# First of four layers: plain fp32 products on masked tiles in place of three products of rounded halves

## The chip, the cores and the metric

The kernel runs on one core of a Trainium2 chip. The core has TensorE (matrix products into PSUM), VectorE, ScalarE and GpSimd (element-wise work), and SyncE, whose queue here issues the transfers. Each engine works through its own queue in order, and they meet only at semaphores. The metric is the device time of one execution in microseconds; less is better.

## The reference, cut to what matters

Four small layers follow one another on 32 samples of 32 tokens, 128 features each. The change touches only the first. There every sample has an expert of eight, chosen by its id, with its own two weight matrices of 128x512 and 512x128:

```python
Wi_b = Wi[expert_idx]; Wo_b = Wo[expert_idx]          # per sample, fp32
h = gelu(einsum('bsh,bhi->bsi', x, Wi_b) + bi_b, approximate=False)
o = einsum('bsi,bih->bsh', h, Wo_b) + bo_b
r = o + x                                             # then layer norm over the features
y = (r - mean) * rsqrt(var + 1e-12) * gamma_b + beta_b
```

The second layer rotates pairs of features, the third is a mixture of eight experts with a router (in the code: `moe_up`, `moe_down`), the fourth is attention with a feed-forward part.

## The kernel before, in words

The 1024 tokens are taken as T = 8 tiles of 128. A tile holds J = 4 samples of 32 tokens, which may want four different experts. The product for a tile therefore runs once per sample j with that sample's expert: the stationary operand is the transposed tile with all but the 32 columns of sample j set to zero (the "masked tile", `xm_*`; for the down projection `hm_*`), the moving operand is the expert's weights, found by an address in a register (`bass.ds(e, F)`), and the four results add up in one PSUM bank. A first product with a one-hot matrix and `table` adds the biases.

To hold nearly fp32 precision with the rounded format `F32R`, every operand is kept as two rounded halves, and `product` takes three of the four partial products:

```python
def product(out, w_hi, w_lo, m_hi, m_lo, start, stop):
    mm(out, w_hi, m_hi, start, False)
    mm(out, w_hi, m_lo, False, False)
    return mm(out, w_lo, m_hi, False, stop)
```

The halves are made on the chip. The weights Wi (2 MB) and Wo (2 MB) come in four transfers each into `stage` and `stage_wo`. ScalarE rounds a part to its high half (`wi_part`, `wo_part`), and VectorE or GpSimd subtracts that from the original for the low half (`wi_lo`, `wo_hl`). VectorE splits the masked inputs (`masked_x`), and in each tile ScalarE writes `hm_hi` from PSUM and VectorE `hm_lo` (`masked_h_lo`). The down projection `l0_down` multiplies `hm_hi` with both halves of Wo side by side (256 columns) and `hm_lo` with the high half (128 columns), so its two result halves stand side by side too, and `residual` on VectorE adds them.

The order of TensorE's work is written out by hand: after small setup products (rotation, the style network `hyp`, the time embedding) come `l0_up(0)`, and then for each tile t: `l0_turn(t)` (four transposes of the gelu output), `l0_up(t+1)`, from t = 2 one transpose for the third layer (`l2_turn`), and `l0_down(t)`. The third layer's stream of `moe_up` and `moe_down` follows; its weights w1 pass through `stage` as well, and w2 goes to where `stage_wo` lies, so both transfers wait in SyncE's queue for the splits.

Of the kernel before, what the change touches and what calls it, by code (L numbers as in the profile page):

```python
# [88 lines left out]
def build(nc, x_tm_d, x_t_d, ids_d, early_d, late_d, tables_d, wi_d, wo_d, w1_d, w2_d, fside_d, mask_d, out_d):  # L89
    ctx = ExitStack()  # L90
    with ctx:
# [49 lines left out]
        gel = sb("gel", [P, 2, F])  # L141
        region_d = [free[0]]
# [27 lines left out]
        stage_wo = sb("stage_wo", [P, 4, 1024], at=list(region_e))  # L170
# [105 lines left out]
        wi_lo_ready, wo_lo_dve = sem("wi_lo_ready"), sem("wo_lo_dve")  # L276
        xm_ready, hm_lo_ready, o_read, var_ready = sem("xm_ready"), sem("hm_lo_ready"), sem("o_read"), sem("var_ready")
# [15 lines left out]
        wi_hi_ready, wo_hi_ready, w1_hi_ready = sem("wi_hi_ready"), sem("wo_hi_ready"), sem("w1_hi_ready")  # L293
        gel_ready, hm_hi_ready, h_ready, sq_ready = sem("gel_ready"), sem("hm_hi_ready"), sem("h_ready"), sem("sq_ready")
# [5 lines left out]
        zeroed, wo_lo_ready, w1_lo_ready = sem("zeroed"), sem("wo_lo_ready"), sem("w1_lo_ready")  # L300
        rstd_ready, srstd_ready, pool_link, bias_ready = sem("rstd_ready"), sem("srstd_ready"), sem("pool_link"), sem("bias_ready")
        sub_ready, v_zeroed = sem("sub_ready"), sem("v_zeroed")
        of_sample_ready, wi_lo_pool = sem("of_sample_ready"), sem("wi_lo_pool")
# [27 lines left out]
        @block.sync  # L331
        def _(sp):
            sp.dma_start(ids[:, :], ids_d).then_inc(d_ids, 16)
            sp.dma_start(early[:, :], early_d).then_inc(d_early, 16)
            for k in range(4):
                sp.dma_start(stage[:, k, :], wi_d[:, k * 1024:(k + 1) * 1024]).then_inc(d_wi[k], 16)
                if k == 0:
                    sp.dma_start(x_t[:, :], x_t_d).then_inc(d_xt, 16)
                if k == 2:
                    sp.dma_start(table_raw[:, :], tables_d).then_inc(d_table, 16)  # L340
            for k in range(4):
                sp.dma_start(stage_wo[:, k, :], wo_d[:, k * 1024:(k + 1) * 1024]).then_inc(d_wo[k], 16)
            sp.dma_start(rows_tm[:, :, :], x_tm_d).then_inc(d_xtm, 16)
            for k in range(4):
                sp.wait_ge(wi_lo_pool if k == 1 else wi_lo_ready, (1, 1, 2, 3)[k])
                sp.dma_start(stage[:, k, :], w1_d[:, k * 1024:(k + 1) * 1024]).then_inc(d_w1[k], 16)
            sp.wait_ge(wo_lo_ready, 2)
            sp.wait_ge(wo_lo_dve, 2)
            sp.dma_start(w2[:, :], w2_d).then_inc(d_w2, 16)
            sp.wait_ge(o_done, T)  # L350
            sp.dma_start(mask[:, :], mask_d).then_inc(d_mask, 16)
            sp.dma_start(bias[:, :, :, :, :], fside_d).then_inc(d_bias, 16)
            sp.dma_start(late[:, :], late_d).then_inc(d_late, 16)
            for hv in range(2):
                sp.wait_ge(out_ready, hv + 1)
                sp.dma_start(out_d[:, hv * 4:hv * 4 + 4, :], out_tm[:, hv * 4:hv * 4 + 4, :]).then_inc(d_out, 16)
            sp.wait_ge(d_out, 32)

        @block.gpsimd
        def _(pool):  # L360
            def link(ins):
# [7 lines left out]
            pool.memset(xm_hi[:, :, :].bitcast(F32), 0.0).then_inc(zeroed, 1)  # L369
            pool.memset(xm_lo[:, :, :].bitcast(F32), 0.0).then_inc(zeroed, 1)  # L370
# [7 lines left out]
            pool.wait_ge(wi_hi_ready, 2)  # L378
            pool.tensor_tensor(wi_lo[:, 1024:2048], stage[:, 1, :], wi_hi[:, 1024:2048].bitcast(F32), ALU.subtract)\
                .then_inc(wi_lo_pool, 1)  # L380
            for k in (1, 3):
                w = slice(k * E, (k + 1) * E)
                pool.wait_ge(wo_hi_ready, k + 1)
                pool.tensor_tensor(wo_hl[:, w, 1, :], by_tile(stage_wo[:, k, :]), wo_hl[:, w, 0, :].bitcast(F32),
                                   ALU.subtract).then_inc(wo_lo_ready, 1)
# [83 lines left out]
        def _(act):  # L469
            def wi_part(k):  # L470
                w = slice(k * 1024, (k + 1) * 1024)
                act.wait_ge(d_wi[k], 16)
                act.activation(wi_hi[:, w], stage[:, k, :], ACT.Copy).then_inc(wi_hi_ready, 1)

            def wo_part(k):
                act.wait_ge(d_wo[k], 16)
                act.activation(wo_hl[:, k * E:(k + 1) * E, 0, :], by_tile(stage_wo[:, k, :]), ACT.Copy)\
                    .then_inc(wo_hi_ready, 1)

# [6 lines left out]
            wi_part(0)  # L486
            act.wait_ge(hyp_done, 1)
            act.activation(hyp[0:64, 0, :], b7[0:64, 0:32], ACT.Copy).then_inc(hyp_ready, 1)
            wi_part(1)
            act.wait_ge(hyp_done, 2)  # L490
            act.activation(hyp[:, 1, :], b7[:, 32:64], ACT.Relu, bias=col("hyp_b1")).then_inc(hyp_ready, 1)
            wi_part(2)
            act.wait_ge(hyp_done, 3)
            act.activation(hyp[:, 2, :], b7[:, 64:96], ACT.Identity, bias=col("hyp_b2")).then_inc(hyp_ready, 1)
            wi_part(3)
# [4 lines left out]
            for k in range(4):  # L500
                wo_part(k)
# [114 lines left out]
            for t in range(T):  # L616
                if t == 0:
                    act.wait_ge(zeroed, 4)
# [77 lines left out]
        def _(dve):  # L696
# [53 lines left out]
            def masked_h_lo(t):  # L750
                dve.wait_ge(hm_hi_ready, t + 1)
                dve.tensor_tensor(diag(hm_lo[:, :, :]), by_chunk(bank[T_BANK[t % 2]][:, :]),
                                  diag(hm_hi[:, :, :].bitcast(F32)), ALU.subtract).then_inc(hm_lo_ready, 1)
# [7 lines left out]
            dve.wait_ge(zeroed, 2)  # L761
            masked_x(0)
            masked_x(1)
            for k in (0, 2, 3):

                w = slice(k * 1024, (k + 1) * 1024)
                dve.wait_ge(wi_hi_ready, k + 1)
                dve.tensor_tensor(wi_lo[:, w], stage[:, k, :], wi_hi[:, w].bitcast(F32), ALU.subtract)\
                    .then_inc(wi_lo_ready, 1)
            table_halves()  # L770
            for k in (0, 2):

                w = slice(k * E, (k + 1) * E)
                dve.wait_ge(wo_hi_ready, k + 1)
                dve.tensor_tensor(wo_hl[:, w, 1, :], by_tile(stage_wo[:, k, :]), wo_hl[:, w, 0, :].bitcast(F32),
                                  ALU.subtract).then_inc(wo_lo_dve, 1)
# [19 lines left out]
            def residual(t):  # L796
# [4 lines left out]
                link(dve.tensor_tensor(row[:, :], row[:, :], o[:, D:2 * D], ALU.add))  # L801
# [101 lines left out]
            dve.wait_ge(zeroed, 4)  # L903
# [3 lines left out]
            masked_h_lo(0)  # L907
# [5 lines left out]
            for t in range(1, T):  # L913
                masked_h_lo(t)
# [242 lines left out]
        def _(pe):  # L1157
# [47 lines left out]
            def l0_up(t):  # L1205

                pe.wait_ge(xm_ready, t + 1)
                if t == 0:
                    pe.wait_ge(onehot_ready, 1)
                    pe.wait_ge(table_ready, 1)  # L1210
                    pe.wait_ge(wi_lo_ready, 3)
                    pe.wait_ge(wi_lo_pool, 1)
# [13 lines left out]
            def l0_turn(t):  # L1226
                pe.wait_ge(gel_ready, t + 1)
                if t >= 2:
                    pe.wait_ge(hm_lo_ready, t - 1)
# [4 lines left out]
            def l0_down(t):  # L1234
# [19 lines left out]
            wo_flat = wo_hl[:, :, :, :].rearrange("p c h d -> p (c h d)")  # L1254
# [172 lines left out]
            pe.wait_ge(zeroed, 4)  # L1427
# [181 lines left out]
```

## Time and profile before

| | |
|---|---|
| three timed runs | 296.93, 300.23, 305.77 us; median 300.23 |
| the profiled execution: its span, the one time its page gives | 297.5 us |
| TensorE matmul busy | 262.5 us, 88% of the span |
| VectorE / ScalarE / GpSimd busy | 171.5 / 121.4 / 76.4 us |
| mean granted TensorE clock | 0.931 of full speed |
| first layer's up projection of tile 0 starts | 22.50 us |
| third layer's first large product | 92.69 us |

The span runs from the first to the last instruction of the profiled execution. The timed runs are other executions; they lie 8.8 us apart. In the rows below, times are microseconds from the span's start unless a column says ns. PE is TensorE; a plain fp32 matrix product leaves two PE records, a rounded one leaves one.

### The profile page before, as it was taken

To read this page: it belongs to the slowest core of one execution; us is meant where nothing else is said; L and a number is where in the kernel's file an instruction comes from. 1 tells how busy PE (TensorE), PEld (TensorE's weight loads), DVE (VectorE), ACT (ScalarE), POOL (GpSimd) and SP (SyncE) were. 2 spreads that over 40 slices of the span, in tenths; PEclk is the share of its full clock that TensorE was granted. 3 is DMA by queue.
4 is the path that set the end of the run, shared out by engine and by line. 5 is a ranking of instruction groups with operands and counts; after the bars stand their busy time and mean duration, and the time that the engine had idled before them with its cause. 6 is when DMAs were issued, how large, how long until landed. Compare 5 with 4: busy or idle time off the path is not lost.

```text
span 297.5 us, 4085 instructions
## 1 busy us (share of the span) xinstructions
PE 262.5 (88%) x1354; PEld 178.4 (60%) x1354; DVE 171.5 (58%) x412; ACT 121.4 (41%) x207; POOL 76.4 (26%) x84
## 2 busy tenths in 40 slices
PE   0188999999989999999999699979999778976995
PEld 0176888888878555565545455536566365864574
DVE  3989257667664765377213834513556688677720
ACT  1395553312114545545444226780333206440531
POOL 6437015554251121593000600000321210122100
PEclk9999999999999999999999969996899979555999
DMA  6993700000004600000000000000000000000010
GB/s 223 388 372 125 284 1 2 0 2 0 3 0 172 272 0 0 1 2 0 0 0 0 2 0 2 0 0 0 2 0 0 2 0 2 0 1 2 0 37 35
DMA packets 3237, 14.39 MB, mean 48 GB/s; under 512 B 490, under 2 KB 618, under 8 KB 2834
## 3 DMA queue, kind: packets, MB, share of 16 engines
q1 hardware_dynamic: 3218, 14.14, 12.9%
q8 instruction: 12, 0.20, 0.3%
q14 instruction: 7, 0.06, 0.1%
HBM read 13.61 MB, written 0.52 MB: 48 GB/s over the span
## 4 chain that ended last, share of the span: by engine, by line
PE 80%; DVE 11%; ACT 3%; issue 3%; DMA 1%; POOL 0%; SPq 0%; DVEq 0%; ACTq 0%
PE bank L1159 76%; DVE nrm_tm L959 2%; DVE recip L1026 2%; DVE words L715 1%; DMA early<-in_early 1%; PE bank L1231 1%; ACT vb L591 1%; PE bank L1322 1%; DVE stat L949 1%; PE bank L1398 1%; DVE ctx_t L981 1%; DVE y_gated L941 0%; DVE rows_tm L966 0%; DVE h_t L944 0%; ACT L483 0%
## 5 line engine op out<-in xcount | busy, mean ns | idle before, releaser
L555 ACT ACTIVATE relu_r<-bank,early 128x512 f32<-128x512 f32 x64 | 43.7, 687 | 73.0 <-PE bank L1159 72.9
L1159 PE MATMUL bank<-relu_r,w 128*128 128x512 f32 x128 | 69.5, 628 | 0.0
L1159 PE MATMUL bank<-hf_hi,w_hi 128*128 128x512 f32 x64 | 45.1, 705 | 0.0
L1159 PE MATMUL bank<-wo_hl,hm_hi 128*128 x128 | 30.8, 338 | 0.0
L390 POOL TENSOR_SCALAR veps<-stat 128x1 f32<-128x1 f32 (+1 forms) x20 | 4.4, 220 | 101.9 <-DVE stat L788 56.1
L1159 PEld LDWEIGHTS bank<-relu_r,w 128*128 128x128 f32 x128 | 23.4, 194 | 10.0 <-issue 5.1
L941 DVE TENSOR_TENSOR y_gated<-bank,gate_w 128x512 f32<-128x512 f32 x16 | 11.0, 688 | 30.7 <-ACT gate_w L567 26.3
L1159 PE MATMUL bank<-wo_hl,hm_lo 128*128 x128 | 28.5, 222 | 0.0
L438 POOL TENSOR_TENSOR sc<-sc,smax 128x512 f32<-128x512 f32 x8 | 8.4, 1047 | 78.0 <-DVE smax L1017 78.0
L1159 PEld LDWEIGHTS bank<-kx,qx 64*128 64x128 f32 x128 | 19.1, 255 | 12.7 <-issue 10.5
L1159 PE MATMUL bank<-hf_lo,w_hi 128*128 128x512 f32 x64 | 26.0, 406 | 0.0
L1159 PE MATMUL bank<-hf_hi,w_lo 128*128 128x512 f32 x64 | 25.9, 405 | 0.0
L1159 PEld LDWEIGHTS bank<-wo_hl,hm_hi 128*128 128x128 f32 x128 | 24.1, 188 | 2.0 <-issue 2.0
L1159 PEld LDWEIGHTS bank<-wo_hl,hm_lo 128*128 128x128 f32 x128 | 24.5, 191 | 0.0
L1159 PE MATMUL bank<-kx,qx 64*128 64x64 f32 x128 | 20.4, 336 | 3.8 <-ACT vb L591 2.3
L1159 PEld LDWEIGHTS bank<-hf_hi,w_hi 128*128 128x128 f32 x64 | 12.5, 195 | 13.0 <-issue 12.4
L1159 PEld LDWEIGHTS bank<-hf_lo,w_hi 128*128 128x128 f32 x64 | 12.6, 197 | 10.4 <-issue 10.3
L1009 DVE SCALAR_TENSOR_TENSOR sc<-bank,bias 128x256 f32<-128x256 f32 x16 | 6.6, 419 | 17.2 <-PE bank L1159 17.0
L1159 PEld LDWEIGHTS bank<-hf_hi,w_lo 128*128 128x128 f32 x64 | 12.4, 194 | 3.0
L391 POOL TENSOR_TENSOR rstd<-veps,minus_half 128x1 f32<-128x1 f32 (+1 forms) x20 | 13.7, 684 | 1.7
L1159 PE MATMUL bank<-wi_hi,xm_hi 128*128 x32 | 14.1, 439 | 0.0
L622 ACT ACTIVATE hm_hi<-bank 128x512 fp32r<-128x512 f32 x8 | 4.8, 594 | 21.9 <-PE bank L1231 21.9
(201 smaller groups left out, 478.1 us busy)
## 6 DMA issues: line engine op xcount, KB each, us to landing
stage<-in_wi SPq DMA_DIRECT2D x4, 512.0 KB, 7.7
stage_wo<-in_wo SPq DMA_DIRECT2D x4, 512.0 KB, 11.3
stage<-in_w SPq DMA_DIRECT2D x4, 512.0 KB, 4.8
w<-in_w SPq DMA_DIRECT2D x1, 2048.0 KB, 7.9
bias<-in_fside SPq DMA_DIRECT2D x1, 2048.0 KB, 8.3
late<-in_late SPq DMA_DIRECT2D x1, 1026.0 KB, 10.8
early<-in_early SPq DMA_DIRECT2D x1, 669.0 KB, 3.8
x_t<-in_x_t SPq DMA_DIRECT2D x1, 512.0 KB, 6.5
```

The source lines that it names most:

```text
L390: link(pool.tensor_scalar(shifted[:, 0:n], in_, eps, None, ALU.add))
L391: pool.tensor_tensor(out, shifted[:, 0:n], minus_half[:, 0:n], ALU.pow).then_inc(ready, 1)
L438: pool.tensor_tensor(a, a, per_sample(smax[:, n, :]), ALU.subtract).then_inc(sub_ready, 1)
L555: act.activation(relu_r[:, q % SLOTS, :], bank[HID_BANK[q % 3]][:, :], ACT.Relu, bias=col("exp_b1", e * C + c)).then_inc(relu_ready, 1)
L591: act.activation(out[:, j, :, :, f], ps[S * j:S * (j + 1), :, :, f], ACT.Copy).then_inc(v_ready, 1)
L622: act.activation(diag(hm_hi[:, :, :]), by_chunk(bank[T_BANK[t % 2]][:, :]), ACT.Copy)\
L715: dve.tensor_copy(words[:, :], words_f[:, :]).then_inc(words_ready, 1)
L941: then(dve.tensor_tensor(y_gated[:, :], bank[Y_BANK[hv][e % 2]][:, :], gate_w[:, :], ALU.mult), gated, n + 1)
L959: dve.tensor_scalar(nrm_tm[:, 4 * (n % 2) + i, :], rows[:, i, :], stat4[:, i, 6:7], rstd4[:, i:i + 1], ALU.subtract, ALU.mult).then_inc(nr ...
L1009: dve.scalar_tensor_tensor(a, ps[:, :, 0, :], SCALE, b, ALU.mult, ALU.add).then_inc(score_added, 1)
L1026: dve.reciprocal(recip[:, c], bank[SUM_BANK[hv]][:, c]).then_inc(recip_ready, 1)
L1159: return pe.matmul(out, lhsT, rhs, start=start, stop=stop)
```

## The change

Wi and Wo are loaded straight to `wi` and `wo` in plain fp32, and the splits are gone from ScalarE, VectorE and GpSimd, as are the waits of SyncE's queue for them. The transfers of x and the tables are issued ahead of Wi. The masked tiles are plain fp32 too (`xm`, `hm`, the latter now double buffered), so `masked_x` is a copy alone and `masked_h_lo` is gone. `l0_up` runs one fp32 product of 512 columns per sample in place of three rounded ones, `l0_down` one fp32 product of 128 columns per sample and chunk in place of two rounded ones of 256 and 128. `residual` adds one half only. The products with `table` stay as they are. The other layers are untouched.

```diff
         region_a = [free[0]]
-        wi_hi = sb("wi_hi", [P, E * F], F32R)
-        wi_lo = sb("wi_lo", [P, E * F], F32R)
-        region_b = [free[0]]
-        wo_hl = sb("wo_hl", [P, E * C, 2, P], F32R)
+        wi = sb("wi", [P, E * F])
+        region_b = [region_a[0] + 8 * E * F]
+        wo = sb("wo", [P, E * F])
+        free[0] = region_b[0] + 8 * E * F
         region_c = [free[0]]
-        xm_hi = sb("xm_hi", [P, 2, J * MASKED], F32R)
-        xm_lo = sb("xm_lo", [P, 2, J * MASKED], F32R)
-        hm_hi = sb("hm_hi", [P, C, J * MASKED], F32R)
-        hm_lo = sb("hm_lo", [P, C, J * MASKED], F32R)
+        xm = sb("xm", [P, 2, J * MASKED])
+        hm = sb("hm", [P, 2, C, J * MASKED])
...
             sp.dma_start(early[:, :], early_d).then_inc(d_early, 16)
+            sp.dma_start(x_t[:, :], x_t_d).then_inc(d_xt, 16)
+            sp.dma_start(table_raw[:, :], tables_d).then_inc(d_table, 16)
             for k in range(4):
-                sp.dma_start(stage[:, k, :], wi_d[:, k * 1024:(k + 1) * 1024]).then_inc(d_wi[k], 16)
-                if k == 0:
-                    sp.dma_start(x_t[:, :], x_t_d).then_inc(d_xt, 16)
-                if k == 2:
-                    sp.dma_start(table_raw[:, :], tables_d).then_inc(d_table, 16)
+                sp.dma_start(wi[:, k * 1024:(k + 1) * 1024], wi_d[:, k * 1024:(k + 1) * 1024]).then_inc(d_wi[k], 16)
             for k in range(4):
-                sp.dma_start(stage_wo[:, k, :], wo_d[:, k * 1024:(k + 1) * 1024]).then_inc(d_wo[k], 16)
+                sp.dma_start(wo[:, k * 1024:(k + 1) * 1024], wo_d[:, k * 1024:(k + 1) * 1024]).then_inc(d_wo[k], 16)
             sp.dma_start(rows_tm[:, :, :], x_tm_d).then_inc(d_xtm, 16)
             for k in range(4):
-                sp.wait_ge(wi_lo_pool if k == 1 else wi_lo_ready, (1, 1, 2, 3)[k])
                 sp.dma_start(stage[:, k, :], w1_d[:, k * 1024:(k + 1) * 1024]).then_inc(d_w1[k], 16)
-            sp.wait_ge(wo_lo_ready, 2)
-            sp.wait_ge(wo_lo_dve, 2)
             sp.dma_start(w2[:, :], w2_d).then_inc(d_w2, 16)
...
-            pool.memset(hm_hi[:, :, :].bitcast(F32), 0.0).then_inc(zeroed, 1)
-            pool.memset(hm_lo[:, :, :].bitcast(F32), 0.0).then_inc(zeroed, 1)
+            pool.memset(hm[:, :, :, :], 0.0).then_inc(zeroed, 1)
...
                 act.wait_ge(t_done, t + 1)
-                if t >= 1:
-                    act.wait_ge(o_done, t)
-                act.activation(diag(hm_hi[:, :, :]), by_chunk(bank[T_BANK[t % 2]][:, :]), ACT.Copy)\
-                    .then_inc(hm_hi_ready, 1)
+                if t >= 2:
+                    act.wait_ge(o_done, t - 1)
+                act.activation(diag(hm[:, t % 2, :, :]), by_chunk(bank[T_BANK[t % 2]][:, :]), ACT.Copy)\
+                    .then_inc(hm_ready, 1)
...
-                link(dve.tensor_copy(diag(xm_hi[:, t % 2, :]), src))
-                dve.tensor_tensor(diag(xm_lo[:, t % 2, :]), src, diag(xm_hi[:, t % 2, :].bitcast(F32)),
-                                  ALU.subtract).then_inc(xm_ready, 1)
...
+                dve.tensor_copy(diag(xm[:, t % 2, :]), src).then_inc(xm_ready, 1)
...
-                link(dve.tensor_tensor(row[:, :], row[:, :], o[:, D:2 * D], ALU.add))
...
                     own = slice(j * P, (j + 1) * P)
-                    ins = product(out, xm_hi[:, t % 2, own], xm_lo[:, t % 2, own],
-                                  wi_hi[:, bass.ds(e, F)], wi_lo[:, bass.ds(e, F)], False, j == J - 1)
+                    ins = mm(out, xm[:, t % 2, own], wi[:, bass.ds(e, F)], False, j == J - 1)
                 ins.then_inc(h_done, 1)
...
                     for c in range(C):
-                        at = e * 2 + c * 2 * P
-                        mm(o[:, 0:2 * D], hm_hi[:, c, own], wo_flat[:, bass.ds(at, 2 * P)], False, False)
-                        ins = mm(o[:, 0:D], hm_lo[:, c, own], wo_flat[:, bass.ds(at, P)], False,
-                                 j == J - 1 and c == C - 1)
+                        at = e + c * P
+                        ins = mm(o[:, 0:D], hm[:, t % 2, c, own], wo[:, bass.ds(at, P)], False, j == J - 1 and c == C - 1)
                 ins.then_inc(o_done, 1)
```

ScalarE's queue at the start of the program, before the change. `hyp` and `time_emb` belong to the small setup networks, `stage` holds the raw weights:

```order
L483 ACTIVATE time_emb<-trig 128x32 [waits trig_ready]
L473 ACTIVATE wi_hi<-stage 128x1024 [waits d_wi0]
L488 ACTIVATE hyp<-bank 64x32 [waits hyp_done]
L473 ACTIVATE wi_hi<-stage 128x1024 [waits d_wi1]
L491 ACTIVATE hyp<-bank,early 128x32 [waits hyp_done]
L473 ACTIVATE wi_hi<-stage 128x1024 [waits d_wi2]
L494 ACTIVATE hyp<-bank,early 128x32 [waits hyp_done]
L473 ACTIVATE wi_hi<-stage 128x1024 [waits d_wi3]
L497 ACTIVATE hyp<-bank,early 64x32 [waits hyp_done]
L499 ACTIVATE table<-table_raw 40x1024 [waits d_table]
```

The same place of ScalarE's queue after the change:

```order
L454 ACTIVATE time_emb<-trig 128x32 [waits trig_ready]
L458 ACTIVATE hyp<-bank 64x32 [waits hyp_done]
L460 ACTIVATE hyp<-bank,early 128x32 [waits hyp_done]
L462 ACTIVATE hyp<-bank,early 128x32 [waits hyp_done]
L464 ACTIVATE hyp<-bank,early 64x32 [waits hyp_done]
L466 ACTIVATE table<-table_raw 40x1024 [waits d_table]
```

The four roundings of Wi that stood between the `hyp` steps are gone; the steps follow one another.

TensorE's queue at the end of `l0_up(1)` and the start of `l0_down(0)`, before the change; REGISTER_ALU and ISA compute and set the register address of the next moving operand:

```order
L1159 MATMUL bank<-wi_hi,xm_hi 128x512
L1159 REGISTER_ALU
L1159 MATMUL bank<-wi_lo,xm_hi 128x512
L1159 MATMUL bank<-wi_hi,xm_lo 128x512
L1159 MATMUL bank<-table,onehot 128x512 [waits wo_lo_dve,wo_lo_ready,hm_lo_ready]
L1159 ISA
L1159 MATMUL bank<-wo_hl,hm_hi 128x256
L1159 MATMUL bank<-wo_hl,hm_lo 128x128
L1159 ISA
L1159 MATMUL bank<-wo_hl,hm_hi 128x256
```

The same place of TensorE's queue after the change:

```order
L1101 ISA
L1101 MATMUL bank<-wi,xm 128x512
L1101 MATMUL bank<-table,onehot 128x512 [waits d_wo2,d_wo1,d_wo3,d_wo0,hm_ready]
L1101 REGISTER_ALU
L1101 MATMUL bank<-wo,hm 128x128
L1101 ISA
L1101 MATMUL bank<-wo,hm 128x128
```

Three products per sample became one in the up projection and two per chunk became one in the down projection; `l0_down(0)` waits for ScalarE's `hm` and Wo's transfers in place of the three splits.

## Rows read from the trace of the kernel before

**Rows 1.** The page, the chain that ended last, by engine.
```profile
PE 80%; DVE 11%; ACT 3%; issue 3%; DMA 1%; POOL 0%; SPq 0%; DVEq 0%; ACTq 0%
```

**Rows 2.** The chain in order of time: start, duration, what.
```profile
14.35 0.95 ACT wi_hi L473
...
15.43 6.37 PE bank L1159 x26
21.80 0.70 issue
22.50 5.11 PE bank L1159 x13
```

**Rows 3.** The timeline of all engines in the setup: start, duration, instruction.
```profile
13.80 1.02 PE L1159 MATMUL bank<-rot_row,of_sample 32*128 32x8 f32 x4
...
18.92 1.05 ACT L499 ACTIVATE table<-table_raw 40x1024 fp32r<-40x1024 f32 x1
...
21.07 1.21 DVE L757 TENSOR_TENSOR table<-table_raw,table 8x1024 fp32r<-8x1024 f32 x1
```

**Rows 4.** TensorE's timeline in the first up projection.
```profile
24.21 0.63 PE L1159 MATMUL bank<-wi_hi,xm_lo 128*128 x1
24.64 0.63 PE L1159 MATMUL bank<-wi_hi,xm_hi 128*128 x1
...
26.29 0.40 PE L1159 MATMUL bank<-wi_lo,xm_hi 128*128 x1
```

**Rows 5.** TensorE's timeline steady: ups of tile 7, downs of tile 6, next transposes.
```profile
78.36 0.50 PE L1159 MATMUL bank<-wi_hi,xm_hi 128*128 x1
78.69 0.40 PE L1159 MATMUL bank<-wi_lo,xm_hi 128*128 x1
...
81.01 0.39 PE L1159 MATMUL bank<-wi_hi,xm_lo 128*128 x1
...
81.87 0.39 PE L1159 MATMUL bank<-wo_hl,hm_hi 128*128 x1
82.15 0.33 PE L1159 MATMUL bank<-wo_hl,hm_hi 128*128 x1
...
85.62 0.62 PE L1231 MATMUL bank<-early,gel 128*128 128x128 f32 x4
```

**Rows 6.** TensorE's timeline, two plain fp32 products of 512 columns in a row.
```profile
178.55 1.02 PE L1159 MATMUL bank<-relu_r,w 128*128 128x512 f32 x2
179.41 1.02 PE L1159 MATMUL bank<-x_t,late 128*128 128x512 f32 x2
```

**Rows 7.** The timeline at the end of the first layer; in brackets idle time and releaser.
```profile
86.90 0.69 DVE L752 TENSOR_TENSOR hm_lo<-bank,hm_hi 128x512 fp32r<-128x512 f32 x1 [0.20 <-ACT hm_hi L622]
...
87.65 0.50 PE L1159 MATMUL bank<-table,onehot 40*128 40x512 f32 x1 [1.41 <-DVE hm_lo L752]
...
91.30 0.69 DVE L853 TENSOR_TENSOR hf_lo<-hf,hf_hi 128x512 fp32r<-128x512 f32 x1 [0.70 <-ACT hf_hi L539]
...
92.69 0.48 PE L1159 MATMUL bank<-hf_hi,w_hi 128*128 128x512 f32 x1
```

**Rows 8.** TensorE's timeline, plain fp32 products of 128 columns (two records each).
```profile
282.76 1.95 PE L1159 MATMUL bank<-late,ffn_h 128*128 128x128 f32 x16
284.54 0.60 PE L1404 MATMUL bank<-early,nrm_tm 128*128 128x128 f32 x4
...
288.56 1.16 PE L1159 MATMUL bank<-late,ffn_h 128*128 128x128 f32 x8
289.56 1.02 PE L1159 MATMUL bank<-h_t,late 128*128 128x512 f32 x2
```

**Rows 9.** The page's DMA issues (last column us to landing), and the timeline.
```profile
stage<-in_wi SPq DMA_DIRECT2D x4, 512.0 KB, 7.7
...
6.73 0.51 SPq L343 DMA_DIRECT2D rows_tm<-in_x_tm  x1
```

**Rows 10.** Windows: stretch, length, busy us (records) by engine, granted clock, DMA.
```profile
172.00:176.00 4.00, 4.00 (x8) 2.24 (x8) 0.23 (x1) 0.69 (x1) 0.00 (x0) 0.50 0.00 0
```

More of the change, by code:

```diff
@@ L131, in build @@
         region_a = [free[0]]
-        wi_hi = sb("wi_hi", [P, E * F], F32R)
-        wi_lo = sb("wi_lo", [P, E * F], F32R)
-        region_b = [free[0]]
-        wo_hl = sb("wo_hl", [P, E * C, 2, P], F32R)
+        wi = sb("wi", [P, E * F])
+        region_b = [region_a[0] + 8 * E * F]
+        wo = sb("wo", [P, E * F])
+        free[0] = region_b[0] + 8 * E * F
         region_c = [free[0]]
-        xm_hi = sb("xm_hi", [P, 2, J * MASKED], F32R)
-        xm_lo = sb("xm_lo", [P, 2, J * MASKED], F32R)
-        hm_hi = sb("hm_hi", [P, C, J * MASKED], F32R)
-        hm_lo = sb("hm_lo", [P, C, J * MASKED], F32R)
+        xm = sb("xm", [P, 2, J * MASKED])
+        hm = sb("hm", [P, 2, C, J * MASKED])
         gel = sb("gel", [P, 2, F])
+        free[0] = region_c[0] + 34 * 1024
         region_d = [free[0]]
@@ L275, in build @@
         setup_done, wo_bias_ready = sem("setup_done"), sem("wo_bias_ready")
-        wi_lo_ready, wo_lo_dve = sem("wi_lo_ready"), sem("wo_lo_dve")
-        xm_ready, hm_lo_ready, o_read, var_ready = sem("xm_ready"), sem("hm_lo_ready"), sem("o_read"), sem("var_ready")
+        xm_ready, o_read, var_ready = sem("xm_ready"), sem("o_read"), sem("var_ready")
         nrm_ready = sem("nrm_ready")
@@ L292, in build @@
         softplus_ln, table_hi_ready = sem("softplus_ln"), sem("table_hi_ready")
-        wi_hi_ready, wo_hi_ready, w1_hi_ready = sem("wi_hi_ready"), sem("wo_hi_ready"), sem("w1_hi_ready")
-        gel_ready, hm_hi_ready, h_ready, sq_ready = sem("gel_ready"), sem("hm_hi_ready"), sem("h_ready"), sem("sq_ready")
+        w1_hi_ready = sem("w1_hi_ready")
+        gel_ready, hm_ready, h_ready, sq_ready = sem("gel_ready"), sem("hm_ready"), sem("h_ready"), sem("sq_ready")
         hf_hi_ready, gates_e, comb_t_ready, relu_ready = sem("hf_hi_ready"), sem("gates_e"), sem("comb_t_ready"), sem("relu_ready")
@@ L298, in build @@
         h4_ready, ffn_ready = sem("h4_ready"), sem("ffn_ready")
-        zeroed, wo_lo_ready, w1_lo_ready = sem("zeroed"), sem("wo_lo_ready"), sem("w1_lo_ready")
+        zeroed, w1_lo_ready = sem("zeroed"), sem("w1_lo_ready")
         rstd_ready, srstd_ready, pool_link, bias_ready = sem("rstd_ready"), sem("srstd_ready"), sem("pool_link"), sem("bias_ready")
         sub_ready, v_zeroed = sem("sub_ready"), sem("v_zeroed")
-        of_sample_ready, wi_lo_pool = sem("of_sample_ready"), sem("wi_lo_pool")
+        of_sample_ready = sem("of_sample_ready")
         rot_done, hyp_done, ada_done = sem("rot_done"), sem("hyp_done"), sem("ada_done")
@@ L366, in _ @@
             link.n = 0
-            pool.memset(xm_hi[:, :, :].bitcast(F32), 0.0).then_inc(zeroed, 1)
-            pool.memset(xm_lo[:, :, :].bitcast(F32), 0.0).then_inc(zeroed, 1)
+            pool.memset(xm[:, :, :], 0.0).then_inc(zeroed, 1)
             pool.wait_ge(d_early, 16)
@@ L373, in _ @@
                 .then_inc(of_sample_ready, 1)
-            pool.memset(hm_hi[:, :, :].bitcast(F32), 0.0).then_inc(zeroed, 1)
-            pool.memset(hm_lo[:, :, :].bitcast(F32), 0.0).then_inc(zeroed, 1)
+            pool.memset(hm[:, :, :, :], 0.0).then_inc(zeroed, 1)
             link(pool.memset(minus_half[:, :], -0.5))
[L378 to L385, printed above, removed]
             def power(out, in_, eps, ready, shifted=veps):
@@ L499, in _ @@
             act.activation(table[:, :], table_raw[:, :], ACT.Copy).then_inc(table_hi_ready, 1)
-            for k in range(4):
-                wo_part(k)
             def softplus():
@@ L617, in _ @@
                 if t == 0:
-                    act.wait_ge(zeroed, 4)
+                    act.wait_ge(zeroed, 2)
                 act.wait_ge(t_done, t + 1)
-                if t >= 1:
-                    act.wait_ge(o_done, t)
-                act.activation(diag(hm_hi[:, :, :]), by_chunk(bank[T_BANK[t % 2]][:, :]), ACT.Copy)\
-                    .then_inc(hm_hi_ready, 1)
+                if t >= 2:
+                    act.wait_ge(o_done, t - 1)
+                act.activation(diag(hm[:, t % 2, :, :]), by_chunk(bank[T_BANK[t % 2]][:, :]), ACT.Copy)\
+                    .then_inc(hm_ready, 1)
                 if t + 1 < T:
@@ L745, in masked_x @@
                     dve.wait_ge(h_done, t - 1)
-                link(dve.tensor_copy(diag(xm_hi[:, t % 2, :]), src))
-                dve.tensor_tensor(diag(xm_lo[:, t % 2, :]), src, diag(xm_hi[:, t % 2, :].bitcast(F32)),
-                                  ALU.subtract).then_inc(xm_ready, 1)
[L750 to L753, printed above, removed]
+                dve.tensor_copy(diag(xm[:, t % 2, :]), src).then_inc(xm_ready, 1)
             def table_halves():
@@ L760, in _ @@
             dve.wait_ge(d_xt, 16)
-            dve.wait_ge(zeroed, 2)
+            dve.wait_ge(zeroed, 1)
             masked_x(0)
             masked_x(1)
[L764 to L769, printed above, removed]
-            table_halves()
[L771 to L776, printed above, removed]
+            table_halves()
             dve.wait_ge(ada_done, 1)
@@ L906, in _ @@
                 .then_inc(setup_done, 1)
-            masked_h_lo(0)
             masked_x(2)
@@ L913, in _ @@
             for t in range(1, T):
-                masked_h_lo(t)
                 if t + 2 < T:
@@ L1210, in l0_up @@
                     pe.wait_ge(table_ready, 1)
-                    pe.wait_ge(wi_lo_ready, 3)
-                    pe.wait_ge(wi_lo_pool, 1)
+                    for k in range(4):
+                        pe.wait_ge(d_wi[k], 16)
                 if t >= 2:
@@ L1228, in l0_turn @@
                 if t >= 2:
-                    pe.wait_ge(hm_lo_ready, t - 1)
+                    pe.wait_ge(hm_ready, t - 1)
+                elif t:
+                    pe.wait_ge(setup_done, 1)
                 for c in range(C):
@@ L1237, in l0_down @@
                 o = bank[O_BANK[t % 2]]
-                pe.wait_ge(hm_lo_ready, t + 1)
+                pe.wait_ge(hm_ready, t + 1)
                 if t >= 2:
                     pe.wait_ge(o_read, t - 1)
-                else:
-                    pe.wait_ge(wo_lo_ready, 2)
-                    pe.wait_ge(wo_lo_dve, 2)
+                if t == 0:
+                    for k in range(4):
+                        pe.wait_ge(d_wo[k], 16)
                 mm(o[:, :], onehot[:, t * P:(t + 1) * P], table[:, F:TABLE], True, False)
@@ L1426, in _ @@
             l0_up(0)
-            pe.wait_ge(zeroed, 4)
             for t in range(T):
```

15 lines of the change are left out of this document (removed).

## The prediction

> **What bounds the kernel now.** I read the chain of waits first. TensorE carries 80% of it, so a change pays or costs mostly by what it does to TensorE's queue [rows 1]. Then the same chain in order of time, for the first layer: TensorE's setup products run from 15.43, they start only when ScalarE has got past the first split of Wi (14.35 to 15.30 on the chain), TensorE then stands for 0.70 us, and the first large product starts at 22.50 [rows 2]. From there the layer is a dense stream of TensorE work to about 92. The rows of one steady tile show the stream: twelve `wi` products, then sixteen pairs of `wo` products, then the next transposes, with no idle time named between them [rows 5]. The only other hole is in the last tile, 1.41 us, for the low half of the masked activations [rows 7]. So the split work on ScalarE, VectorE and GpSimd costs time only before 22.50 and in the last tile; in between it lies under TensorE.
>
> **The price of a plain fp32 product.** The trace has no plain fp32 product on `wi` or `wo`, but it has the two shapes. One of 128x512 leaves two records and holds the queue for 0.86 us: 178.55 to 179.41 [rows 6]. One rounded (fp32r) product of 512 columns takes 0.232 us: from 78.69 to 81.01 are ten of them in 2.32 us [rows 5]. So a plain one costs 0.86 where three rounded ones cost 0.70, 0.16 us more. For 128x128 with another stationary tile each time, sixteen records (eight products) take 282.76 to 284.54, so 0.2225 us each; four others, 288.56 to 289.56, took 0.25 each [rows 8]. A pair of `hm_hi` and `hm_lo` products today takes 3.75 us / 16 = 0.234 (81.87 to 85.62) [rows 5]. I take 0.2225 for the new one, since that stretch is the longer and has the same pattern of a new stationary tile per product, and keep 0.25 for the range.
>
> **The sum, part by part.**
> - *Start of the first up projection.* Without its split, ScalarE goes from 14.35 straight to the first setup copy, which waits for nothing else. TensorE is then bound by its own rotation products, 13.80 + 1.02 = 14.82 [rows 3], and the next setup product starts there and not at 15.43: 0.61 us earlier. No other row of the setup waits for a split, so it ends at 21.80 - 0.61 = 21.19. The 0.70 us of standing [rows 2] was for the low half of the table on VectorE, 21.07 to 22.28, itself queued behind the splits of Wi. ScalarE's table copy now starts about 0.6 us before 18.92, ends near 19.4, and VectorE needs 1.21 us more: 20.6 [rows 3]. That is before 21.19, so TensorE's own queue is late next. The start moves from 22.50 to 21.19: -1.3 us.
> - *The first up projection.* It starts slowly: products of 512 columns stand 0.43 us apart (24.21, 24.64), which is 1.2 GHz, and from 26.29 on they are short (0.40 us) [rows 4] as the steady ones of [rows 5] are, 0.23 apart, the level of 2.4 GHz. In 3.8 us from the start at 22.50 eight rounds of 512 columns went through, and the whole took 5.1 us [rows 2]. The new one has one table product and four plain ones of four rounds each (0.86 / 4 = 0.215 us), 17 rounds: 3.8 + 9 x 0.215 = 5.7. If the clock rises as long after the start as now: +0.6. If it rises at the same moment as now, 26.3, 1.3 us more go slowly, which is 3 rounds and 0.65 us more; I keep that for the range.
> - *Seven more up projections.* Four experts each, 0.86 - 3 x 0.232 = 0.164 us: +0.66 per tile. All on the path, as the stream has no hole: +4.6 us.
> - *Eight down projections.* 16 x 0.234 = 3.75 now. Then 16 x 0.2225, and the first interval, longer by 0.05 today, stays: 3.61. -0.14 each, -1.1 us. At 0.25 each it is +0.25 per tile, +2.0 us instead.
> - *Last tile.* The 1.41 us hole holds ScalarE's copy and then VectorE's subtraction, 0.69 us from 86.90 [rows 7]. The second goes: -0.7 us. ScalarE's copy stays and is late next.
> - *At nothing.* On VectorE the subtraction for `hm_lo`, for `xm_lo` and the add of the second half of `o` go in every tile; TensorE waited for none but the last. The chain by which the third layer starts ends in `hf_lo` at 91.30 + 0.69 = 91.99, while TensorE came to its first product of it at 92.69 [rows 7]: 0.7 us of slack, and VectorE gains more than TensorE does there. The zeroing of `hm` on GpSimd is as many elements as before. The w1 and w2 loads start earlier; nothing of TensorE waits for either now. The new direct wait on Wi's transfers costs nothing: they took 7.7 us in the middle from issue, and the queue had issued these and Wo's before 6.73 [rows 9], while TensorE asks at 21.19.
>
> Sum: -1.3 + 0.6 + 4.6 - 1.1 - 0.7 = +2.1 us. The profiled execution spans 297.5 us, so its like would span 299.6. The median of the three runs is 300.23, 2.7 above that span; the three lie 8.8 us apart. I add the sum to the median: **302.3 us**, +0.7%. About 2% (6 us) is what a measurement of this kernel can tell from no change.
>
> **Rivals.**
> - *The gain and loss cancel.* The three engines are free, the layer starts at 21.2 and the ups cost a little less than priced, or the clock rises sooner. For: the first product after the table is spaced 0.33 (78.36 to 78.69) against 0.232 later [rows 5], so some of the cost today may be that of addresses, of which fewer are left. With the 0.1 saved on each of 28 experts' products, were it paid there too: -2.8, so 299.5. Against: the ten later intervals hold two address computations and show nothing of them.
> - *The down projection does not gain.* What holds a pair at 0.234 today may be the two weight loads and the address; those stay two and one. Then the -1.1 goes, and at 0.25 it turns to +2.0: sum +3.2 to +5.2, 303.5 to 305.5.
> - *Slower: the weight load of a plain product is exposed.* Each of the 32 + 128 plain products has a register address set before it, and the static ones in [rows 8] have none. If the load of the next stationary tile can't run ahead past that, half of a 0.2225 us product is added to each: 0.11 x 160 = 17.8 us, so 320. It decides from (6 - 2.1) / 160 = 0.024 us per product on, which is little. Against: the pairs of today also have an address before each and keep to 0.234 [rows 5]. The Trainium skill (TensorE: Matmul & The Clock Gate, "Back-to-back issue gap") gives about 81 ns for a matmul of 128 columns in a stream of weight loads and matmuls, and (FP8 and Floating Point Precision, "TensorE Precision Notes") four passes for true fp32. Together that would be an estimated 0.32 us per down product and 12.5 us more in all, about 315. The rows show 0.2225 for those four passes, so the measurement decides against it.
> - *Faster.* From 172 to 176 the granted clock stood at 0.50, the level of 1.2 GHz, with TensorE busy throughout [rows 10]. Those 4 us of work would take 2 at full clock. Such a stretch may be missed or come anew when the later layers are moved by 2 us, since what TensorE does before it falls elsewhere; it is worth 2 us either way and can make part of the spread of the three runs. Faster by over 6 us needs two of them missed and the first rival: 299.5 - 4 = 295.5, and a median that lies low by 1.3 more.
>
> **How the numbers follow.** The forecast has 0.6, cancelling 0.13, the down projection 0.15, the exposed load 0.06, and the faster case 0.06. The spread of medians is laid over all: three runs 8.8 us apart let a median move by some 3 us. The range takes in the first three: from 299.5 - 2.5 to 305.5 + 2.5, so 297 to 308. Faster by over 2% (below 294.2): 0.06. Slower by over 2% (above 306.2): the exposed load and the upper part of the forecast and of the down rival: 0.16. The same: 0.78.
>
> **What would show it.** In the profile of the changed kernel: the first table product near 21.2 with no idle time before it; `wi` products of two records 0.86 us apart; `wo` products 0.22 to 0.25 apart; tiles of about 8.6 us where they are 8.1 to 8.2 now; the hole of the last tile at 0.7, for ScalarE; the first large product of the third layer near 94.8. It is wrong if `wo` products stand over 0.25 apart, if TensorE waits for VectorE or a transfer within the layer, or if the third layer starts before 92.7.

## The result, and the profile after

The changed kernel took 305.87 us (median of four runs, 303.56 to 306.19), the kernel before 298.61 (median of four beside them, 296.93 to 305.77). The ratio is 1.024 with a 95% interval of 1.017 to 1.032: slower, but whether by 2% is not settled. This ratio and those below leave out each set's runs over 1.5% above its own fastest, here the 305.77 of the kernel before and none of the changed kernel's four, though all four lie over 1.5% above the 297.21 that it reached later. Six more runs of the changed kernel (e5 below) have a lower median, 303.0. Over all runs of the study, none left out, the means are 300.14 for the kernel before (56 runs, standard deviation 3.0) and 303.8 for the changed one (10 runs, 2.9), so +3.7 us or 1.2%.

The profiled execution of the changed kernel took 305.87 us and spans 304.0. Its chain by engine, which answers to [rows 1]:

```profile
PE 81%; DVE 11%; issue 3%; ACT 2%; DMA 1%; POOL 0%; SPq 0%; DVEq 0%; ACTq 0%
```

The chain in order of time (start, duration, what) for the setup, the first tile and the last, against [rows 2]:

```profile
13.44 14.57 PE bank L1101 x41
28.01 0.02 issue
28.03 0.61 ACT gel L479
28.64 0.04 issue
28.68 0.66 PE bank L1174 x4
...
90.74 0.61 ACT hm L587
91.34 0.04 issue
91.39 6.56 PE bank L1101 x47
```

No split and no standing is left between 13.44 and 28.01: setup and first up projection are one piece. The last tile waits for ScalarE's copy alone. TensorE's timeline (start, duration, instruction, records), against [rows 3 to 5] and [rows 7]:

```profile
21.00 0.79 PE L1101 MATMUL bank<-table,onehot 40*128 40x512 f32 x1
21.72 6.28 PE L1101 MATMUL bank<-wi,xm 128*128 x8
...
73.46 3.70 PE L1101 MATMUL bank<-wi,xm 128*128 x8
77.00 0.27 PE L1197 MATMUL bank<-early,nrm_tm 128*128 128x128 f32 x1
...
77.63 3.84 PE L1101 MATMUL bank<-wo,hm 128*128 x32
81.30 0.60 PE L1174 MATMUL bank<-early,gel 128*128 128x128 f32 x4
...
90.10 0.60 PE L1174 MATMUL bank<-early,gel 128*128 128x128 f32 x4
91.39 0.50 PE L1101 MATMUL bank<-table,onehot 40*128 40x512 f32 x1 [0.69 <-ACT hm L587]
...
96.30 0.48 PE L1101 MATMUL bank<-hf_hi,w_hi 128*128 128x512 f32 x1
```

Two rows of the kernel before that neither group has, the first transposes and the end of the ups of tile 7:

```profile
28.38 0.63 PE L1231 MATMUL bank<-early,gel 128*128 128x128 f32 x4 [0.78 <-ACT gel L514]
...
81.24 0.27 PE L1258 MATMUL bank<-early,nrm_tm 128*128 128x128 f32 x1
```

Read by differences of starts:

| part of the first layer | before | after | difference |
|---|---|---|---|
| start of the first up projection | 22.50 | 21.00 | -1.5 |
| first up projection, to the gelu | 5.1 | 7.0 | +1.9 |
| gelu and its handover, first tile | 0.77 | 0.67 | -0.1 |
| first transposes to last transposes, 7 tiles | 57.24 | 61.42 | +4.2 |
| last transposes to last down | 2.03 | 1.29 | -0.7 |
| last down and logits | 5.04 | 4.91 | -0.1 |
| third layer starts | 92.69 | 96.30 | +3.6 |

Within a steady tile, four up products take 3.54 us (73.46 to 77.00) where twelve took 2.88, and sixteen downs 3.67 (77.63 to 81.30) where the pairs took 3.75.

In the first up projection the weight loads of the changed kernel (PEld) show where the pace changes, and the window beside them has the granted clock in the third number from its end:

```profile
26.15 0.34 PEld L1101 LDWEIGHTS bank<-wi,xm 128*128 128x128 f32 x1 [0.52 <-issue]
26.98 0.19 PEld L1101 LDWEIGHTS bank<-wi,xm 128*128 128x128 f32 x1 [0.49 <-issue]
```

```profile
22.00:24.00 2.00, 2.00 (x3) 0.89 (x4) 0.46 (x3) 0.00 (x0) 0.00 (x0) 1.00 1.12 453
```

The clock column reads 1.00 there, in both kernels, although products of 512 columns stand 0.43 us apart where they stand 0.23 apart later. So the level in this stretch is read from the pace of the products. In e1 below the same pace comes with a recorded clock of 0.50, the level of 1.2 GHz, which bears the reading out.

The spans differ by 6.5 us, though, so 2.9 more were lost behind the first layer, in code that the change does not touch. Two windows of the changed kernel (stretch, length, busy us and records by engine, granted clock), then the same two of the kernel before:

```profile
196.00:212.00 16.00, 13.67 (x39) 7.92 (x38) 2.65 (x5) 8.11 (x22) 0.00 (x0) 0.76 0.00 0
212.00:230.00 18.00, 18.00 (x62) 11.11 (x61) 8.40 (x18) 4.38 (x8) 3.35 (x4) 0.74 0.01 1
```

```profile
196.00:212.00 16.00, 13.68 (x47) 8.22 (x46) 5.87 (x12) 6.40 (x17) 2.27 (x2) 0.79 0.00 0
212.00:230.00 18.00, 18.00 (x79) 11.07 (x78) 10.35 (x22) 6.85 (x11) 3.14 (x3) 1.00 0.00 1
```

TensorE is busy all through 212 to 230 in both, but in the changed kernel at a mean clock of 0.74, with 62 records where there were 79. Whether that is the change's doing was the first question for the experiments.

### The profile page after: what moved, and what is told of

Same layout as the page of the kernel before. It is cut to its first block, busy times and chain, and to the rows that moved or that the text cites. A ratio compares the mean times of both kernels' runs of the same rounds, so it can differ in the third digit from the quotient of the medians.

```text
span 304.0 us, 3946 instructions
## 1 busy us (share of the span) xinstructions
PE 270.1 (89%) x1322; PEld 171.8 (57%) x1322; DVE 153.0 (50%) x383; ACT 114.2 (38%) x199; POOL 67.1 (22%) x79
## 4 chain that ended last, share of the span: by engine, by line
PE 81%; DVE 11%; issue 3%; ACT 2%; DMA 1%; POOL 0%; SPq 0%; DVEq 0%; ACTq 0%
PE bank L1101 77%; DVE nrm_tm L901 2%; DVE recip L968 2%; DVE words L680 1%; DMA early<-in_early 1%; PE bank L1174 1%; ACT vb L556 1%; DVE stat L891 1%; PE bank L1337 1%; DVE ctx_t L923 0%; DVE y_gated L883 0%; DVE rows_tm L908 0%; DVE h_t L886 0%; DVE ctx_t L975 0%; PE bank L1261 0%
## 5 line engine op out<-in xcount | busy, mean ns | idle before, releaser
L1101 PE MATMUL bank<-relu_r,w 128*128 128x512 f32 x128 | 71.2, 642 | 0.0
L1101 PE MATMUL bank<-wi,xm 128*128 x64 | 32.2, 649 | 0.0
L1101 PE MATMUL bank<-wo,hm 128*128 x256 | 30.7, 278 | 0.0
L1101 PEld LDWEIGHTS bank<-wo,hm 128*128 128x128 f32 x256 | 29.2, 192 | 2.0 <-issue 2.0
L1101 PEld LDWEIGHTS bank<-kx,qx 64*128 64x128 f32 x128 | 20.2, 263 | 13.7 <-issue 11.4
L1101 PE MATMUL bank<-kx,qx 64*128 64x64 f32 x128 | 21.6, 343 | 3.9 <-ACT vb L556 2.3
L1101 PEld LDWEIGHTS bank<-wi,xm 128*128 128x128 f32 x64 | 12.4, 205 | 15.3 <-issue 15.3
L479 ACT ACTIVATE gel<-bank 128x512 f32<-128x512 f32 x8 | 4.8, 597 | 30.0 <-PE bank L1101 30.0
L587 ACT ACTIVATE hm<-bank 128x512 f32<-128x512 f32 x8 | 4.8, 595 | 21.3 <-PE bank L1174 21.3
```

The source lines that it names most:

```text
L479: act.activation(gel[:, t % 2, :], bank[H_BANK[t % 2]][:, :], ACT.Gelu).then_inc(gel_ready, 1)
L587: act.activation(diag(hm[:, t % 2, :, :]), by_chunk(bank[T_BANK[t % 2]][:, :]), ACT.Copy)\
L1101: return pe.matmul(out, lhsT, rhs, start=start, stop=stop)
```

## The experiments

My theory after the traces: the first layer costs 3.6 us, part by part as in the table, and the low-clock stretches behind it are drawn anew in every run. Rivals: the stretches follow from where the later layers lie, or from plain fp32 products in the first layer.

**e1_warm.** Ahead of the setup products, the results thrown away:

```diff
             pe.wait_ge(d_early, 16)
+            for _ in range(6):
+                mm(bank[0][:, :], early[:, 0:P], early[:, 0:F])
             pe.wait_ge(subj_ready, 1)
```

> The changed kernel, with six plain fp32 products of 512 columns from the early constants put on TensorE ahead of the setup products, where it stands idle until 13.44 us; their results are thrown away. Theory A: the first up projection took 7.0 us because 12 of its 17 rounds of 512 columns ran at 1.2 GHz. If the clock is up before it, it takes about 3.8 us and the third layer starts 3 us earlier, near 93, with the time 3 us below the changed kernel. Rival: the small setup products let the clock fall again before 21 us; then the first up projection is as slow as before and the time unchanged within 1 us, or it rises earlier by part of that.

Six runs, mean 307.1 us, median 306.4; ratio 1.022 (1.013 to 1.030). The added work came late, since TensorE first waits for `words`, and so it pushed the setup back. Timelines of TensorE and of its weight loads (PEld), and one window:

```profile
12.21 7.67 PE L1101 MATMUL bank<-early 128*128 128x512 f32 x12 [12.21 <-DVE words L680]
...
22.47 0.83 PE L1101 MATMUL bank<-rot_row,of_sample 32*128 32x8 f32 x6
...
25.26 0.76 PE L1101 MATMUL bank<-table,onehot 40*128 40x512 f32 x1 [0.32 <-issue]
...
29.53 0.34 PEld L1101 LDWEIGHTS bank<-wi,xm 128*128 128x128 f32 x1 [0.52 <-issue]
...
30.86 0.19 PEld L1101 LDWEIGHTS bank<-wi,xm 128*128 128x128 f32 x1 [0.24 <-issue]
```

```profile
24.00:26.00 2.00, 1.69 (x6) 1.14 (x6) 1.94 (x6) 1.11 (x1) 0.00 (x0) 0.50 1.04 440
```

The setup rotation products ran in 0.83 us where they had taken 1.45, so the clock was up for them. By the first up projection it was down again: the window from 24 to 26 has it at 0.50, and the weight loads stand 0.85 us apart at 0.34 us each until 30.4. The rival holds: a warm-up ahead of the setup is lost in the setup, and this kernel lost 3.9 us in the layer for nothing (third layer from 100.19).

**e2_down_only.** The kernel before with Wo loaded plain and this in the down projection; the up projection and the splits of Wi stay:

```diff
-                        mm(o[:, 0:2 * D], hm_hi[:, c, own], wo_flat[:, bass.ds(at, 2 * P)], False, False)
-                        ins = mm(o[:, 0:D], hm_lo[:, c, own], wo_flat[:, bass.ds(at, P)], False,
-                                 j == J - 1 and c == C - 1)
+                        ins = mm(o[:, 0:D], hm[:, t % 2, c, own], wo[:, bass.ds(at, P)], False, j == J - 1 and c == C - 1)
```

> The kernel before, with the down projection alone changed: Wo loaded straight to its place in plain fp32, plain hm tiles, one product in place of two; the up projection keeps its three rounded products and the splits of Wi. Theory A (each part costs what its own rows show): start at 22.50 as before, each down projection 3.67 us in place of 3.75, the hole of the last tile 0.69 in place of 1.41, so the third layer starts near 91.4 in place of 92.69 and the time is 1.3 us lower than before. Rival: what costs is plain fp32 as such, by the clock of the later layers; then it has low-clock stretches as the changed kernel has and is 2 us or more slower than before.

Twelve runs, mean 296.96 us; ratio 0.984 (0.976 to 0.992). TensorE's timeline:

```profile
22.50 0.76 PE L1128 MATMUL bank<-table,onehot 40*128 40x512 f32 x1 [0.70 <-issue]
...
81.27 3.84 PE L1128 MATMUL bank<-wo,hm 128*128 x32
84.95 0.60 PE L1202 MATMUL bank<-early,gel 128*128 128x128 f32 x4
86.23 0.50 PE L1128 MATMUL bank<-table,onehot 40*128 40x512 f32 x1 [0.69 <-ACT hm L606]
...
91.15 0.48 PE L1128 MATMUL bank<-hf_hi,w_hi 128*128 128x512 f32 x1
```

The downs take 3.68, the hole is 0.69, the third layer starts 1.5 us earlier than in the kernel before. Plain fp32 in the downs does not slow the later layers (201.5 us here, 204.8 before). This half of the change, alone, is faster than both kernels.

**e3_up_only.** The changed kernel with Wo split on chip and the two rounded down products back; the up projection stays plain, as this part of its difference from the kernel before shows:

```diff
-                    ins = product(out, xm_hi[:, t % 2, own], xm_lo[:, t % 2, own],
-                                  wi_hi[:, bass.ds(e, F)], wi_lo[:, bass.ds(e, F)], False, j == J - 1)
+                    ins = mm(out, xm[:, t % 2, own], wi[:, bass.ds(e, F)], False, j == J - 1)
```

> The changed kernel with the down projection put back: Wo split on chip, hm in halves, two rounded products; the up projection is plain fp32. Theory A: start near 21.0, first up projection about 7.0, seven more at 3.54 in place of 2.88, downs 3.75, hole 1.41, so the third layer starts near 97.6 (5 us later than before) and the time is 5 us over before, plus or minus the low-clock stretches. Rival: the ups cost only together with plain downs, or the splits of Wo, which now run beside the first tile, delay the first down projection: a wait at the first down.

Six runs, mean 306.0 us; ratio 1.019 (1.010 to 1.029). TensorE's timeline:

```profile
33.90 0.50 PE L1133 MATMUL bank<-table,onehot 40*128 40x512 f32 x1
...
93.35 0.50 PE L1133 MATMUL bank<-table,onehot 40*128 40x512 f32 x1 [1.41 <-DVE hm_lo L732]
...
98.39 0.48 PE L1133 MATMUL bank<-hf_hi,w_hi 128*128 128x512 f32 x1
```

The first down, at 33.90, follows its up without a wait, so the splits of Wo delay nothing. The old hole of 1.41 is back. The third layer starts 5.7 us later than before, 0.8 over the expectation's 97.6 of which 0.46 is the later start of this execution's setup (21.46). The time is 5.8 over the mean of the kernel before. The two halves of the change come out with opposite signs.

**e4_shift.** The kernel before with sixteen rounded products between the first and the third layer:

```diff
+            for _ in range(4):
+                mm(bank[0][:, :], wi_hi[:, 0:P], wi_hi[:, 0:F])
+                mm(bank[1][:, :], wi_hi[:, 0:P], wi_lo[:, 0:F])
+                mm(bank[0][:, :], wi_lo[:, 0:P], wi_hi[:, 0:F])
+                mm(bank[1][:, :], wi_lo[:, 0:P], wi_lo[:, 0:F])
             logits(0)
```

> The kernel before, with sixteen rounded products of 512 columns added between the first and the third layer, results thrown away: 16 x 0.232 = 3.7 us of dense work, so all later layers lie as far back as in the changed kernel (third layer from 96.4). Theory A: the low-clock stretch after the values of the attention layer grew from 6.4 to 16 us because of where it lies; then this kernel shows the long stretch too and is 6 to 7 us over before. Rival B: the stretch is drawn anew in each run whatever the kernel; then the median is 3.7 us over before. Rival C: plain fp32 products in the first layer cause it; then the median is 3.7 us over before and the long stretch never shows.

Twelve runs, mean 303.1 us, 3.0 over the mean of the kernel before; the ratio is 1.003 (0.997 to 1.009). TensorE's timeline shows the sixteen in 3.7 us:

```profile
92.25 0.46 PE L1159 MATMUL bank<-wi_hi 128*128 128x512 f32 x1
...
95.99 0.95 PE L1159 MATMUL bank<-early,hf 128*128 128x8 f32 x8
96.80 0.49 PE L1159 MATMUL bank<-hf_hi,w_hi 128*128 128x512 f32 x1
```

With the later layers as far back as in the changed kernel, they took 301.6 - 96.8 = 204.8 us, as they did in the kernel before (297.5 - 92.69). The long stretch did not come. That speaks against its being tied to the place; 3.0 is the added work within the error of the means (about 1.2 us). The ratio shows less than that work; the table behind e7 takes this up.

**e5_after_again.** The changed kernel, unaltered.

> The changed kernel once more, unaltered, for the size of the whole. Theory A: the first layer costs 3.6 us and the later layers nothing but a drawn share of low-clock stretches, so over more runs the difference of the means to the kernel before settles at 3 to 5 us (1.0 to 1.6%). Rival C (plain fp32 in the first layer also slows the later layers): it stays at 6 us or more.

Six runs, mean 302.8 us, median 303.0 (297.2 to 307.7); the 17 runs of the kernel before beside it have a mean of 299.1, so +3.7. TensorE's timeline, its weight loads, and ScalarE's gelu:

```profile
21.83 0.79 PE L1101 MATMUL bank<-table,onehot 40*128 40x512 f32 x1
22.55 5.71 PE L1101 MATMUL bank<-wi,xm 128*128 x8
...
26.13 0.34 PEld L1101 LDWEIGHTS bank<-wi,xm 128*128 128x128 f32 x1 [0.52 <-issue]
26.82 0.19 PEld L1101 LDWEIGHTS bank<-wi,xm 128*128 128x128 f32 x1 [0.35 <-issue]
...
28.30 0.60 ACT L479 ACTIVATE gel<-bank 128x512 f32<-128x512 f32 x1 [7.19 <-PE bank L1101]
...
96.57 0.48 PE L1101 MATMUL bank<-hf_hi,w_hi 128*128 128x512 f32 x1
```

The later layers took 301.3 - 96.57 = 204.7 us here, 3.0 less than in the first trace of the same kernel. So the 2.9 us behind the first layer were a draw. In the first layer this execution began its first up projection 0.83 us later than the first trace and ended it only 0.27 later.

**e6_late_start.** The changed kernel with one more wait:

```diff
                     for k in range(4):
                         pe.wait_ge(d_wi[k], 16)
+                    pe.wait_ge(setup_done, 1)
```

> The changed kernel, with one wait added ahead of the first up projection, on VectorE's setup copy that ends at 22.5 us, so that it starts at about 22.55 as in the kernel before and not at 21.0. Theory of the fixed moment: the clock rises at 26 to 27 us from the span's start whatever stands there; then the first up projection ends near 28.4, only 0.4 us later than without the wait, and the early start was worth next to nothing. Rival: with plain products the clock rises about 6 us after their start where it rose about 3.8 us after the start of rounded ones; then it rises near 28.5, the first up projection ends at 29.5, and the early start was worth its whole 1.5 us while the plain product costs the extra 2 us of slow clock. Time: 0.4 us or 1.5 us over the changed kernel.

Twelve runs, mean 303.4 us (298.7 to 307.9), the same as the changed kernel within the error of the means; the ratio to the kernel before is 1.001 (0.996 to 1.006). ScalarE's and TensorE's timelines and the weight loads:

```profile
23.05 0.76 PE L1101 MATMUL bank<-table,onehot 40*128 40x512 f32 x1 [1.57 <-DVE rot_c L849]
23.74 5.18 PE L1101 MATMUL bank<-wi,xm 128*128 x8
...
26.46 0.34 PEld L1101 LDWEIGHTS bank<-wi,xm 128*128 128x128 f32 x1 [0.52 <-issue]
27.04 0.19 PEld L1101 LDWEIGHTS bank<-wi,xm 128*128 128x128 f32 x1 [0.24 <-issue]
...
28.96 0.60 ACT L479 ACTIVATE gel<-bank 128x512 f32<-128x512 f32 x1 [8.27 <-PE bank L1101]
```

Against e5, TensorE starts 1.2 us later and ends the first up projection 0.7 us later (28.96 against 28.30); against the first trace, 2.05 later and 0.9. The clock rose at about 27, not six us after the start. The rival falls, and 0.6 to 1.1 us of the early start were lost to the slow clock.

**e7_down_again.** The kernel of e2, unaltered.

> The kernel with the down projection alone changed, once more and unaltered, since its first mean lay 3.6 us under the kernel before where its trace shows 1.5 us less in the first layer. Theory A: the 1.5 us are the work saved and the rest was a luck of low-clock stretches; the new mean lies 0.5 to 3 us under the kernel before. Rival: something in the later layers is faster for good; then it lies 3.5 us or more under it again.

Seven runs, mean 295.9 us, median 297.2 (291.5 to 303.1); ratio 0.974 (0.968 to 0.980). Both sets together: mean 296.6 over 19 runs, 3.6 +/- 0.9 below the kernel before, where the first layer of e2 shows 1.5. This execution spans 301.3. Its clock rose late in the first up projection, which is of rounded products here:

```profile
27.66 0.49 PE L1128 MATMUL bank<-wi_hi,xm_hi 128*128 x1
27.99 0.40 PE L1128 MATMUL bank<-wi_lo,xm_hi 128*128 x1
```

One window of it, and the same window of e2:

```profile
212.00:230.00 18.00, 18.00 (x49) 10.71 (x48) 5.51 (x12) 3.58 (x6) 2.09 (x2) 0.52 0.00 0
```

```profile
212.00:230.00 18.00, 18.00 (x71) 10.32 (x69) 9.67 (x21) 7.84 (x13) 4.95 (x4) 1.00 0.00 0
```

One kernel, two executions: a clock of 0.52 in one and 1.00 in the other, 49 records against 71. The second set alone lies 4.2 us under the kernel before, past the 3.5 that the expectation set for its rival. Where the 2 us beyond the work saved come from is taken up behind the next table.

Over the nine traces, the time from the third layer's start to the end of the span:

| kernel | third layer starts | from there to the end |
|---|---|---|
| before | 92.69 | 204.8 |
| changed; again (e5) | 96.30; 96.57 | 207.7; 204.7 |
| down only (e2); again (e7) | 91.15; 92.22 | 201.5; 209.1 |
| up only (e3) | 98.39 | 203.4 |
| shift (e4) | 96.80 | 204.8 |
| late start (e6) | 97.21 | 199.8 |
| warm-up (e1) | 100.19 | 204.8 |

The right column runs over 9 us. It does not follow the left one, and the two kernels that have two traces each differ from themselves by 3.0 and 7.6 us.

Every run, traced or not, has its mean granted clock on record, and it accounts for most of this. Over 52 runs of the kernel before, a straight line gives 2.5 us less for each 0.01 of mean clock, with 0.9 us of scatter about it. The other kernels, set against that line at their own clock:

| kernel | runs | over the line, us (standard error) | third layer later than before, us |
|---|---|---|---|
| changed, both sets | 10 | +3.4 (0.4) | 3.6; 3.9 |
| down only, both sets | 19 | -1.6 (0.2) | -1.5; -0.5 |
| up only | 6 | +4.7 (0.5) | 5.7 |
| shift | 12 | +3.9 (0.2) | 4.1 |
| late start | 12 | +4.5 (0.3) | 4.5 |
| warm-up | 6 | +4.0 (0.6) | 7.5 |

At equal clock the whole difference is that of the first layer, within some two standard errors. For down-only this is e2's; e7 began its setup 0.5 us later, and its clock rose later. The warm-up is apart: its slow stretch around the start of the first layer is on record as 0.50 and lowers its mean clock, where that of the others reads 1.00. Down-only's further 2 us go with the clock, 0.941 in the mean against 0.933: four of its 19 runs had 0.958, which none of the 52 reached. Whether that kernel gets a higher clock for good or drew it by luck stays open. The ratios of e4 and e6 come out near 1, and the five runs of each that count in them had a mean clock of 0.951.

## Why the prediction was right or wrong

The direction and the range held: 302.3 was forecast within 297 to 308, 305.87 came out. The sum behind it was too small: +2.1 forecast, +3.6 in the first layer of the trace. The two medians lie 7.3 us apart, twice what the first layer shows; the rest is what the few runs drew. Without the 2.5 us that the range added for such draws it would have ended at 305.5, so that it held is luck as much as working.

- *Start of the first up projection: -1.3, measured -1.5.* As worked out: TensorE's own setup queue was the last, and the table's low half came before it. Waits for a transfer did not show.
- *First up projection: +0.6, measured +1.9.* **This is the step that failed.** I let the clock rise 3.8 us after the new start, as it had after the old one. It rose at about 27.0 in the first trace (weight loads of 0.34 us up to 26.15, of 0.19 from 26.98) and 26.8 in e5, where the kernel before had it at 26.3 from a start at 22.50. So it was near my other case, the same moment, and beyond its +1.25: some 13 of 17 rounds ran at 1.2 GHz. e6 is the test: a start 1.2 to 2 us later ended the projection only 0.7 to 0.9 later. In e7 the rise came at 27.9 with rounded products, so a late rise does not need plain ones. What stays open is what fixes the moment.
- *Seven more ups: +4.6, measured 7 x (3.54 - 2.88) = +4.6.* The price by shape from other layers held to 0.01 us per tile, and e3 has it without the plain downs. That price is four rounds against three; the Trainium skill's "True FP32: 4 passes" (FP8 and Floating Point Precision, "TensorE Precision Notes") agrees with it.
- *Eight downs: -1.1, measured -0.08 each, -0.6.* 0.2295 us per product against the 0.2225 of the static products: the same sign, half the size; this term was mis-sized by 0.5 us. The rival that the downs would not gain is out, by e2 as well. The exposed weight load did not come either; for 128 columns the Trainium skill's 81 ns per matmul (TensorE: Matmul & The Clock Gate, "Back-to-back issue gap"), over four passes, would have been an estimated 0.32 us, and the measurement decides for 0.23.
- *Last tile: -0.7, measured -0.7,* with ScalarE late next, 0.69.
- *At nothing:* no wait for VectorE, a transfer or o came up in the layer, as expected. The stream had one more hole than the prediction named, the gelu of the first tile, 0.78 us before; it stayed, at 0.69.
- *The later layers.* I put the low-clock stretches on both sides at 2 us each. One alone was worth more: 212 to 230 at 0.74 or 0.52. The nine traces spread by 9 us there. The first four runs of the changed kernel had a mean clock of 0.928 where the six later ones had 0.935, which is part of how +3.7 by the means came out as 1.024 first; the 305.77 that the ratio leaves out is another part.

## What to carry to other kernels

Price a plain fp32 product against its three rounded ones by columns: with 512 moving columns the fourth round shows in full, with 128 both forms cost 0.23 us and the plain one saves the splits. So change the narrow side alone; the kernel with that half is 1.2% faster than the one before by the means, 0.5% of it by the work saved, where the whole change is 1.2% slower. Work that is running when TensorE's clock rises gains less than it is started earlier, 0.7 us of 1.2 in e6. A difference of 1% needs more executions than four when the later layers draw 9 us, and it shows sooner when runs are compared at equal granted clock.

## What the runs showed of the hardware

- The clock rose during six wide products, 7.7 us of dense work, and fell again some 4 us into the small setup products behind them (32 columns and fewer), before the next wide product: 1.00 on record up to 23.5, 0.50 from 24 to 30 (e1).
- At the start of the program the clock column can read 1.00 while products of 512 columns stand 0.43 us apart, the pace that has 0.50 on record in e1.
- TensorE can be busy for the whole of an 18 us window and stay mostly at 1.2 GHz (mean 0.52 in e7) where another execution of the same kernel has 1.00. The products there are of 64 columns and of 512 mixed.
- Products whose moving operand has an address in a register, in plain fp32, took 0.007 us more each than static ones of another layer (0.2295 against 0.2225). Whether the address or another difference between the two streams is the reason, no run here shows.
